# A fused decoder layer: the order of work inside each step, and three banks for gate and up products

**Trace summary.** One profiled execution on the slowest core, in us unless ns is written; L12 is line 12 of the kernel. 1 busy time (PEld: TensorE's weight loads), 2 busy tenths in 40 slices (PEclk: granted clock), 3 DMA queues, 4 the chain that ended last, 5 costly groups with the idle time before them and its releaser, 6 DMA issues. The chain is left out here.

```text
span 308.1 us, 6304 instructions
## 1 busy us (share of the span) xinstructions
PE 257.3 (83%) x2146; PEld 231.3 (75%) x2146; DVE 207.6 (67%) x518; ACT 175.1 (57%) x547; POOL 135.5 (44%) x202
## 2 busy tenths in 40 slices
PE   7877698978699999999992986697687998799791
PEld 7565597967588878887882885596676997699691
DVE  5857655576567895788761489665586759676862
ACT  2466757657556678877782563374334775254341
POOL 4115532433371348446494164553434744452243
PEclk9999999999799999999997799599797999799998
DMA  5980133335256003200044000610000000000000
GB/s 167 242 206 1 18 88 80 97 96 145 78 135 193 0 3 97 63 0 3 0 133 105 3 3 24 189 26 0 0 5 2 21 2 0 2 18 2 1 19 17
DMA packets 25000, 17.60 MB, mean 57 GB/s; under 512 B 4286, under 2 KB 24008, under 8 KB 24392
## 3 DMA queue, kind: packets, MB, share of 16 engines
q1 hardware_dynamic: 23352, 16.66, 20.5%
q10 hardware_dynamic: 1616, 0.53, 0.8%
HBM read 11.69 MB, written 5.25 MB: 55 GB/s over the span
## 5 line engine op out<-in xcount | busy, mean ns | idle before, releaser
L510 POOL TENSOR_TENSOR EX<-EX,RCP 128x512 f32<-128x512 f32 x32 | 33.6, 1050 | 77.9 <-DVE RCP L969 77.8
L635 ACT ACTIVATE EX<-bank,NMX 128x128 f32<-128x128 f32 x128 | 45.2, 370 | 8.5 <-DVE NMX L844 8.2
L1248 PE MATMUL bank<-WD,HT 128*128 128x128 f32 x256 | 38.0, 295 | 7.5 <-ACT WY L621 7.0
L1248 PEld LDWEIGHTS bank<-WD,HT 128*128 128x128 f32 x256 | 33.9, 206 | 8.1 <-issue 5.5
L593 ACT ACTIVATE Th<-bank 128x512 fp32r<-128x512 f32 x32 | 19.1, 598 | 34.9 <-PE bank L1031 34.6
L628 ACT ACTIVATE SG<-bank 128x512 f32<-128x512 f32 x32 | 19.2, 600 | 31.4 <-PE bank L1031 31.0
L1232 PE MATMUL bank<-VP,PTs 128*128 128x128 f32 x256 | 35.3, 281 | 0.0
L863 DVE SCALAR_TENSOR_TENSOR SG<-SG,bank 128x512 f32<-128x512 f32 x32 | 21.7, 679 | 18.7 <-ACT SG L628 18.7
L837 DVE TENSOR_REDUCE NMX<-bank 128x4 f32<-128x512 f32 x32 | 21.7, 684 | 18.6 <-PE bank L1117 16.1
L1232 PEld LDWEIGHTS bank<-VP,PTs 128*128 128x128 f32 x256 | 31.8, 195 | 0.0
L699 ACT ACTIVATE EH<-bank 128x512 f16<-128x512 f32 x32 | 19.3, 603 | 18.6 <-PE bank L1205 18.6
(11 more groups left out here) (177 smaller groups left out, 762.8 us busy)
## 6 DMA issues: line engine op xcount, KB each, us to landing
k_rows<-KT SPq DMA_DIRECT2D x12, 192.0 KB, 2.4
KP<-k_rows SPq DMA_DIRECT2D x4, 576.0 KB
q_rows<-QT SPq DMA_DIRECT2D x12, 192.0 KB, 2.4
QP<-q_rows SPq DMA_DIRECT2D x4, 576.0 KB
GUD<-in_L_ffn_gate_w SPq DMA_DIRECT2D x4, 256.0 KB, 5.2
GUD<-in_L_ffn_up_w SPq DMA_DIRECT2D x4, 256.0 KB, 4.1
GUD<-in_L_ffn_down_w SPq DMA_DIRECT2D x4, 256.0 KB, 3.2
WV<-in_L_attn_Wv SPq DMA_DIRECT2D x1, 512.0 KB, 10.1
```

Source lines behind the costliest of these rows:

```text
L510: g.tensor_tensor(e, e, RCP[:, n % 4, :, None].broadcast_to([P, HU, P]), ALU.mult).then_inc(s["p_norm"], 1)
L635: ins = a.activation(EX[:, n % 3, j * P:(j + 1) * P], bank[S_BANK[n % 2]][:, j * P:(j + 1) * P], ACT.Exp, bias=NMX[:, n % 4, j:j + 1], acc ...
L1248: ins = mm(to[:, h2 * D:(h2 + 1) * D], HT[:, f % 2, i, h2 * P:(h2 + 1) * P], WD[:, e, i, :], start=i == 0, stop=i == 1)
```

**Starting point.**

| quantity | value |
| --- | --- |
| time, median of 3 runs (lowest, highest) | 311.13 us (309.49, 311.44) |
| the profiled execution: time, span of the core | 309.9 us, 308.1 us |
| PE (TensorE matmul) busy | 257.3 us, 83% |
| VectorE (DVE) busy | 207.6 us, 67% |
| ScalarE (ACT) busy | 175.1 us, 57% |
| GpSimd (POOL) busy | 135.5 us, 44% |
| mean granted TensorE clock | 0.953 of full speed |

**Task.**

```python
x = layernorm(x + self_attention(x, gamma, beta, Wq, Wk, Wv, Wo))     # 8 x 128 tokens, D = 128, 16 heads of 64
x = layernorm(x + cross_attention(ctx, x, seq_len, b))                # 16 heads of 8, 128 keys, masked by length
# experts: 8, inner width 256, the two best per token
p = softmax(x @ router_w.T);  top_p, top_i = top_k(p, 2);  top_p /= top_p.sum()
for e in range(8):
    y = silu(x @ gate_w[e].T) * (x @ up_w[e].T) @ down_w[e].T
    out += sum(top_p * (top_i == e))[:, None] * y
x = layernorm(x + out)
```

**Modification.** No operation is added or left out. The order of work inside a step changes on four engines; some pieces move to a step earlier; the gate and up products take three banks in turn.

```diff
-STEPS = F0 + NF + 6
+STEPS = F0 + NF + 5
-        G_BANK, U_BANK = (2, 6), 3
+        EXPERT = (2, 3, 6)
+        g_bank = lambda f: bank[EXPERT[2 * f % 3]]
+        u_bank = lambda f: bank[EXPERT[(2 * f + 1) % 3]]
...
 # SyncE: loads of the keys of groups 2 and 3 one step earlier, outputs too
-                    if (KT_STEP(g) + 2 if g < 2 else UG * g + 13) == n:
+                    if (KT_STEP(g) + 2 if g < 2 else UG * g + 12) == n:
                         keys_in(g)
-                    if F0 + E * (grp + 1) + 4 == n:
+                    if F0 + E * (grp + 1) + 3 == n:
...
 # GpSimd: the probabilities (EX *= RCP) and the expert sum Z now come ahead of the numerators;
 # the low parts EL move ahead of CKT, KT and XV; the numerators and bias_and_mask come last
-                if n == 2:
+                if n == 1:
                     bias_and_mask()
-                f = n - F0 - 3
+                f = n - F0 - 2
...
-                    if KT_STEP(grp) - 1 == n:
+                    if KT_STEP(grp) - 2 == n:
                         if grp == 0:
                             pool.wait_ge(s["ck_in"], 16)
...
 # ScalarE: the tanh of expert f now comes ahead of WY, and WY one step earlier
+                f = n - F0
+                if 0 <= f < NF:
+                    act.wait_ge(s["g_full"], f + 1)
+                    if f >= 2:
+                        act.wait_ge(s["hu_done"], f - 1)
+                    a.activation(SG[...], g_bank(f)[:, :], ACT.Tanh, scale=0.5).then_inc(s["tanh_done"], 1)
-                f = n - F0 - 3
+                f = n - F0 - 2
                 if 0 <= f < NF:
                     ...  # WY, as before
...
 # VectorE: XR ahead of the first scores_max; HT moved from behind the copies PTs, the layer norms
 # and the low parts EL to ahead of them
+                if 0 <= f < NF:
+                    dve.wait_ge(s["gated"], f + 1)
+                    dve.wait_ge(s["u_full"], f + 1)
+                    if f >= 2:
+                        dve.wait_ge(s["dn_full"], f - 1)
+                    v.tensor_tensor(HT[...], u_bank(f)[:, :], gated, ALU.mult).then_inc(s["hu_done"], 1)
                 k = n - PT_LAG
...
 # VectorE: statistics and output of a finished group one step earlier (F0 + E * (grp + 1) + 1, 2, 3)
...
 # TensorE: what the gate and up products wait for
                 elif gu:
-                    pe.wait_ge(s["hu_done"], f)
+                    pe.wait_ge(s["gated"], f)
                 else:
-                    pe.wait_ge(s["gated"], f - 1)
-                to = bank[U_BANK if gu else G_BANK[f % 2]]
+                    pe.wait_ge(s["hu_done"], f - 1)
+                to = (u_bank if gu else g_bank)(f)
```

More of the change, by code:

```diff
@@ L481, in _ @@
                                         ALU.pow).then_inc(s["rstd_ready"], 1)
[L482 to L493, removed]
-                if n == 2:
-                    bias_and_mask()
-                f = n - F0 - 3
+                if n < NU:
+                    pool.wait_ge(s["sum_recip"], n + 1)
+                    e = EX[:, n % 3, :].rearrange("q (h k) -> q h k", h=HU)
+                    g.tensor_tensor(e, e, RCP[:, n % 4, :, None].broadcast_to([P, HU, P]), ALU.mult).then_inc(s["p_norm"], 1)
+                f = n - F0 - 2
                 if 0 <= f < NF:
@@ L505, in _ @@
                                     (Z if e else X2)[:, bs, :], ALU.add).then_inc(s["y_acc"], 1)
[L506 to L510, removed]
                 for b in range(B):
@@ L522, in _ @@
                         g.tensor_tensor(QT[:, 2, :], QR[:, :], QT[:, 1, :], ALU.subtract).then_inc(s["qt_done"], 1)
+                for m in range(NU):
+                    if ST_STEP(m) == n and not by_dve(m):
+                        pool.wait_ge(s["e32_done"], m + 1)
+                        if m >= 4:
+                            pool.wait_ge(s["px_full"], m - 3)
+                        g.tensor_tensor(EL[:, m % 4, :], E32[:, m % 2, :], EH[:, m % 4, :],
+                                        ALU.subtract).then_inc(s["el_pool"], 1)
                 for grp in range(NG):
-                    if KT_STEP(grp) - 1 == n:
+                    if KT_STEP(grp) - 2 == n:
                         if grp == 0:
@@ L552, in _ @@
                         g.tensor_tensor(part(2), src, part(1), ALU.subtract).then_inc(s["vparts_ready"], 1)
[L553 to L560, removed]
+                for b in range(B):
+                    if PXS_STEP(b) + 1 == n:
+                        pool.wait_ge(s["px_read"], b + 1)
+                        part = lambda p: PXS[:, b % 2, :, p * XH:(p + 1) * XH]
+                        num = NUM[:, :].rearrange("q (h d) -> q h d", h=H)
+                        link(g.tensor_tensor(num, part(1), part(2), ALU.add))
+                        link(g.tensor_tensor(num, num, part(0), ALU.add))
+                        pool.wait_ge(s["num_done"], b + 1)
+                        link(g.tensor_tensor(num, num, XR[:, :, None].broadcast_to([P, H, XH]), ALU.mult))
+                        if b >= 2:
+                            pool.wait_ge(s["x2_normed"], b - 1)
+                        g.tensor_tensor(Y2[:, b % 2, :], NUM[:, :], X1[:, b, :], ALU.add).then_inc(s["sums_added"], 1)
+                if n == 1:
+                    bias_and_mask()
                 for grp in range(NG):
-                    if F0 + E * (grp + 1) + 3 == n:
+                    if F0 + E * (grp + 1) + 2 == n:
                         pool.wait_ge(s["last_var"], grp + 1)
@@ L609, in _ @@
                     t_high(t)
-                f = n - F0 - 3
+                f = n - F0
[3 more added lines that the diff above has]
+                        act.wait_ge(s["hu_done"], f - 1)
+                    a.activation(SG[:, f % 2, :, :].rearrange("i c t -> i (c t)"), g_bank(f)[:, :],
+                                 ACT.Tanh, scale=0.5).then_inc(s["tanh_done"], 1)
+                f = n - F0 - 2
                 if 0 <= f < NF:
@@ L622, in _ @@
                     ins.then_inc(s["y_read"], 1)
[L623 to L629, removed]
                 if n < NU:
@@ L845, in _ @@
                                     axis=AX_X, op=ALU.max, negate=True).then_inc(s["max_done"], 1)
-                xs = scores(n)
-                for x in xs[:1]:
-                    scores_max(x)
                 for b in range(B):
@@ L855, in _ @@
                         v.reciprocal(XR[:, :], PXS[:, b % 2, :, VC - 1]).then_inc(s["num_done"], 1)
+                xs = scores(n)
+                for x in xs[:1]:
+                    scores_max(x)
                 for t in t_products(n):
@@ L862, in _ @@
                     gated = SG[:, f % 2, :, :].rearrange("i c t -> i (c t)")
-                    v.scalar_tensor_tensor(gated, gated, 1.0, bank[G_BANK[f % 2]][:, :], ALU.add, ALU.mult).then_inc(s["gated"], 1)
+                    v.scalar_tensor_tensor(gated, gated, 1.0, g_bank(f)[:, :], ALU.add, ALU.mult).then_inc(s["gated"], 1)
                 for kind, i in setup_items(n - 1):
@@ L908, in _ @@
                                         WH[i // 4][:, es, :].bitcast(F32), ALU.subtract).then_inc(s["wl_done"], 1)
+                if 0 <= f < NF:
[3 more added lines that the diff above has]
+                        dve.wait_ge(s["dn_full"], f - 1)
+                    v.tensor_tensor(HT[:, f % 2, :, :].rearrange("i c t -> i (c t)"), u_bank(f)[:, :], gated,
+                                    ALU.mult).then_inc(s["hu_done"], 1)
                 k = n - PT_LAG
@@ L942, in _ @@
                                         ALU.subtract).then_inc(s["el_dve"], 1)
[L943 to L949, removed]
                 for x in xs[1:]:
@@ L993, in _ @@
                     bs = range(GB * grp, GB * grp + GB)
-                    if F0 + E * (grp + 1) + 2 == n:
+                    if F0 + E * (grp + 1) + 1 == n:
                         dve.wait_ge(s["y_acc"], E * (grp + 1))
```

**Effect.** The edit saved 6.5% of the run time.

The changed kernel takes 290.42 us (median of 4 runs, 287.24 to 291.25) against 310.45 us before (4 runs, 309.49 to 311.44): ratio 0.9355, 95% interval 0.9289 to 0.942. It is faster by 20 us, where 10 us were forecast. The profiled execution took 290.39 us with a span of 288.3 us; its mean granted clock is 0.962.

A forecast was written before the change was run, and what follows sets the result against it. TensorE was taken to set the pace, with its 51 us of idling to be won. Gains of 5 (CKT), 4 (bank), 3 (KP), 1 (WY), less 3 for new waits: net 10 us, 311 to 301, range 293 to 309.

The forecast's parts named there:

- That TensorE's waits are what can be won: On TensorE, busy 257.3 of 308.1 us: the gain lies among the 51 us in which it idles.
- WY: TensorE's waits behind WY, 7.0 us, said to hang on the routing weights: 1 us counted as gain.
- CKT: GpSimd's copy, a step earlier: TensorE's 8.9 us wait should vanish, the attention chain takes part back; 5 us gain.
- KP: Cross scores' one wait of 6.2 us: load issued a step earlier, about 4 us, less its own wait; 3 us gain.
- The third bank: Up product waits for the gated product instead of HT (6.4 us in seven waits), HT moves forward: 4 us gain.
- The new waits: Loss of 3 us: GpSimd makes numerators last; VectorE's layer norms and low parts stand behind HT.
- The way to a slower kernel: VectorE's HT (684 ns) waits ahead of low parts EL; 13.7 us over 20 steps, making about 320 us.

The follow-up runs named there:

- the fastest kernel: Kernel before with only the three moves (CKT, KP, WY) plus the three banks and their waits, no order redrawn: 282.79 us, ratio 0.9196.

**Why the prediction was half right.**

**The main cause.** The gain comes from three pieces of work that start a step earlier: GpSimd's copy CKT, which TensorE transposes; the load of the keys KP; and WY, with which ScalarE empties the banks of the down products (with the sum Z, the last layer norm and the tanh ahead of WY). These moves alone, in the kernel before, take it from 309.96 to 286.54 us (ratio 0.9279, interval 0.9198 to 0.936); everything else of the change without them gives 312.3 us (ratio 1.0127). Adding up the medians: the moves 23.4 us, the three banks added to them 3.7 us (286.54 to 282.79), the redrawn order minus 7.6 us (282.79 to 290.42), together 19.5 us of the 20.0 measured. By the ratios to the kernel before, measured beside each, these are some 22, 2.6 and minus 4.9 us. Either way the moves are the bulk of it.

**That TensorE's waits are what can be won** was right for most of it: 14 of the 20 us were idle time of TensorE. The direction and the places were right, too, but 10 us were forecast, and the measured 290.42 us lies below the range of 293 to 309. The sum had no term for the other 5.6 us, by which TensorE's busy time fell; the prediction only said that the clock should rise a little.

**The step that failed: WY.** Only 1 us was counted for it, on the ground that its wait hangs on the routing weights. Taking this move alone back costs 10.1 us (290.42 to 300.49). Two things were misread. First, of TensorE's waits for WY only the 7.0 us at the down products were counted; another 3.9 us stood at cross scores, which take their banks from the same round. In the kernel before:

```profile
PE bank L1117 <- ACT WY L621: 3.9, 2, 2.1
```

Second, the routing weights held TensorE only in the smaller part. ScalarE's wait for them grew from 6.6 us before to 14.2 us after, while TensorE's wait for WY fell from 10.9 to 3.1 us:

```profile
ACT WY L621 <- DVE WT L829: 6.6, 3, 3.9
```

```profile
ACT WY L631 <- DVE WT L832: 14.2, 4, 5.0
```

The 3.1 us that are left do hang on the routing weights, as the prediction had it: TensorE's two waits (1.57 and 1.52 us) stand behind a WY that waited for them, 4.96 and 2.96 us. The rest did not. There the banks were held for two steps by the place of WY in ScalarE's program. A cross score of step 41 needed the bank of the down product of step 40, which ScalarE read only in step 42, behind all its work of step 41. The Trainium skill, "PSUM — Partial Sum Buffer", section "Engine vs sequencer instructions", states that matmuls start and complete in program order and that ScalarE's queue is strictly first in, first out; the trace agrees: at 211.72 us one cross score that waited 2.09 us for its bank held up all the matmuls behind it, and ScalarE then idled 2.15 us for a gate product. With the move taken back, TensorE's waits for WY are 7.4 us longer (10.5 against 3.1 us); the rest of the 10.1 us was not traced to a wait.

**CKT** was put at 5 us, since the chain behind it was to take part of its 8.9 us back. In the traces the kernel is 7.9 us ahead after the last of the four transposes and 6.6 us from the next step on (6.9 us at both in the kernel with the moves alone). So some 2 us were taken back, not 3.9: GpSimd made the copy in time in which it had been idle. CKT was not taken back alone in any run. Taking all three moves back costs 21.9 us (290.42 to 312.3), WY and KP by themselves 10.1 and 3.4 us; that leaves some 8 us for CKT if the three add up, which is not shown.

**KP** was put at 3 us; taking it back costs 3.4 us. The size was right, the reason was not. A step earlier was reckoned as some 4 us; the load left SyncE 19.7 us earlier (139.82 instead of 159.52 us). Some 6 us of that is the lead which the kernel had by then; with the load alone put back it left at 153.59 us, so the new place alone lets it leave 13.8 us earlier, because it no longer stands behind the load of the queries, which waits until these have gone out to DRAM. The wait of 6.2 us for KP is gone and 1.3 us for QP stands there now.

**The third bank** was put at 4 us, because the wait for HT should go, and gives 3.7 us (2.6 us by the ratios), added to the moves alone. The size was right partly by luck. HT's wait of 7.3 us went, but TensorE then waited 2.4 us for the gated product and 2.5 us more for WY; more than half of what the trace gained was busy time of TensorE (2.2 of 3.4 us).

**The new waits** were put at 3 us and are larger: the redrawn order costs 7.6 us (4.9 us by the ratios). Of these, 4.7 us (2.2 by the ratios) come back when only the numerators on GpSimd return to their old place (285.69 us). At the end of step 26 they delay the reciprocal root at the head of step 27; VectorE waits 1.88 us for it, and the self attention loses 2 us in that one step. The remaining 3 us (285.69 against 282.79 us without any redrawn order, measured at the same time) were not tried alone. TensorE's waits for the layer norm's output X grew from 1.8 to 5.4 us; with the numerators back they are still 5.0 us, and without the redrawn order 2.5 us. That points to HT ahead of the layer norm on VectorE, but this is argued, not shown.

**The way to a slower kernel** that was named did not come. HT, the product of gate and up, now waits on VectorE ahead of the low parts EL, and up to 13.7 us were feared from that; among TensorE's waits after the change none for EL is listed.

**What to carry to other kernels.**

When engines run fixed programs with shared buffers, look for the wait that ends in work that the other engine does a step later than it could: moving that piece up one place can free every product behind it, and a first estimate of its worth is the sum of all waits on that piece, at every consumer of the buffer, less those that something else would still hold up. Count a load's gain from what stands ahead of it in its issuer's program, not from the step's length. And putting work last "because nobody needs it yet" has a price if the head of the next step stands behind it on the same engine.

**What the runs showed of the hardware that was not expected.**

TensorE was busy 257.3 us before, 251.7 us after and 246.1 us in the fastest kernel for the same 2146 matmuls, with mean granted clocks of 0.953, 0.962 and 0.983. In the kernel before, eight down-product matmuls took 1.11 us at 211.95 us, where the granted clock was 1.00, and 2.02 us at 218.09 us, where it was 0.50. Both came right behind a cross score that had waited: 2.09 us the first time, through which the clock stayed at 1.00, and 1.80 us the second time, at the end of which it fell; between the two TensorE was busy for about 4 us. The 14 us of idle time that the change took away came with 5.6 us less of busy time, so the gain was larger than the idle time removed. That fewer waits caused the higher clock is argued, not shown.
